# One tap matmul for two channel groups, blocks of 3 by 8, and evictions in turns

## What was changed

Blocks become 3 by 8 (patch 9 x 14 = 126). A unit is still 32 channels of two images, but its four partition blocks are now two groups by two halves of a picture. The weights of the two groups are mixed into one array, group 1 shifted by 7 places, and the normalised image of group 1 is stored shifted by 7 columns of its patch, with the 7 that fall off the end brought to the front of the patch by GpSimd (wrap). So one tap matmul makes banded weights of both groups in the same 126 partitions; DVE takes out group 0, ScalarE group 1, by a scale of 0 or 1 for each partition. Both read every bank, in turns. All transposes come after the taps, with six buffers for their copies. The features stage writes r in chunks of 6 rows, and GpSimd mixes w2. The normalisation goes by halves, ScalarE for group 0 and DVE for group 1.

```diff
-    BR, BC = 4, 6
+    BR, BC = 3, 8
# taps, TensorE
-                    for g in range(2):
-                        if k >= 2:
-                            pe.wait_ge((a_dve, a_act)[g], u * POS + (k - 1))
...
+                    if k >= APS:                 # APS = 4
+                        if k % 2 == 0:
+                            pe.wait_ge(a_act, u * POS + (k - APS + 2))
+                        else:
+                            pe.wait_ge(a_dve, u * POS + (k - APS + 1))
+                    for n, (part, r) in enumerate(terms):
+                        last = pe.matmul(aps[0:PATCH, k % APS, 0:2 * BLK], w2u[:, part, at:at + PATCH],
+                                         r[:, k, :, :].rearrange("p s n -> p (s n)"), start=(n == 0), stop=(n == 2))
+                    last.then_inc(a_ready, 1)
# DVE, each position
+                        dve.wait_ge(a_ready, u * POS + (k + 1))
+                        if k % 2:
+                            dve.wait_ge(a_act, u * POS + k)
+                        dve.tensor_scalar(cols2[:, :, :, 0, k // BC, k % BC, :], blocks_of(k % APS),
+                                          own[:, 0, POS - 1 - k:POS - k], b2u[:, 0, k:k + 1], ALU.mult,
+                                          ALU.add).then_inc(a_dve, 1)
# ScalarE, each position; then the copies of the transposes
+                    for n in range(POS):
+                        k = n ^ 1
+                        if n % 2 == 0:
+                            act.wait_ge(a_ready, u * POS + (k + 1))
+                        else:
+                            act.wait_ge(a_dve, u * POS + (k + 1))
+                        act.activation(cols2[:, :, :, 1, k // BC, k % BC, :], blocks_of(k % APS), ACT.Identity,
+                                       bias=b2u[:, 1, k:k + 1], scale=own[:, 1, POS - 1 - k:POS - k]).then_inc(a_act, 1)
...
+                    for n in range(TG):          # TG = 22
...
+                        act.activation(xt[:, c % RING_T, 4 * half:4 * half + 4, :].rearrange("p n c -> p (n c)"),
+                                       tps[0:PATCH, n % 2, :], ACT.Identity).then_inc(t_copied, 1)
+                        if after and T_FREE[0] <= n + 1 < T_FREE[0] + 4:
+                            normalise(u + 1, 0, n + 1 - T_FREE[0])
+                        if new_images(after):
+                            split(after[0], n)
+                    if after:
+                        for piece in range(4):
+                            normalise(u + 1, 1, piece)
# GpSimd, for each block row c
+                    if c > 0:
+                        pool.wait_ge(t_ready, u * TG + 2 * c)
+                    end = xnq[64:P, :, at + PATCH:at + PATCH + K1]
+                    pool.tensor_tensor(xnq[64:P, :, at:at + K1], end, msk[64:P, 0:1, 0:1].to_broadcast([64, NBC, K1]),
+                                       ALU.mult).then_inc(wrapped, 1)
# TensorE, one unit
                         taps(u, k)
-                        for s, g in transposes_after(k):
-                            transposes(u, s, g)
+                    for c in range(RING_T - 1):  # RING_T = 6
+                        transposes(u, c)
                     pe.wait_ge(a_act, u * POS + POS)
                     pe.wait_ge(a_dve, u * POS + POS)
+                    for c in range(HB):          # HB = 11
+                        products(u, c)
+                        if c + RING_T - 1 < HB:
+                            transposes(u, c + RING_T - 1)
```

More of the change, by code:

```diff
@@ L47 @@
 GC = C // GROUPS
+HB = NBR // 2
+HROWS = HB * BR
+XROWS = HROWS + 2 * HALO
+PITCH = PC * XROWS + K1
+FROWS = 2 * BR
+FCHUNKS = -(-H // FROWS)
 W2_AT = PC * (BR - 1) + BC - 1
@@ L636, in batches @@
         def batches(engine, body):
-            body(0, 0)
-            body(1, 1)
+            body(0, 0, None)
+            body(1, 1, 0)
             with engine.Fori(1, B // 2) as two:
-                body(2 * two, 0)
-                body(2 * two + 1, 1)
-            body(B, 0)
+                body(2 * two, 0, two - 1)
+                body(2 * two + 1, 1, two)
+            body(B, 0, B // 2 - 1)
         def exists(b):
@@ L678, in _, with band @@
                 pool.memset(rb[:, :, :, :, :], 0.0).then_inc(r_zeroed, 1)
+                def band(g):
+                    at = W2_AT + K1 * g
+                    return ones[:, g, at:at + PC * K1 - K1 * g].rearrange("o (i c) -> o i c", c=K1)[:, ::2, :]
+                pool.memset(ones[:, :, :], 0.0).then_inc(ones_set, 1)
+                pool.wait_ge(ones_set, 1)
+                for g in range(2):
+                    pool.memset(band(g), 1.0).then_inc(ones_set, 1)
+                pool.memset(ones[:, 1, 0:K1], 1.0).then_inc(ones_set, 1)
+                pool.wait_ge(w2_in, 16)
+                raw = w2_raw[:, :].rearrange("p (g e n) -> p g e n", e=2, n=W2_LEN)
+                last = W2_AT + PC * (K1 - 1)
+                pool.tensor_copy(w2_mix[:, :, 0:K1], raw[:, :, 1, last:last + K1]).then_inc(w2_mixed, 1)
+                pool.tensor_tensor(w2_mix[:, :, K1:W2_LEN], raw[:, :, 0, K1:W2_LEN], raw[:, :, 1, 0:W2_LEN - K1],
+                                   ALU.add).then_inc(w2_mixed, 1)
                 for b in range(B):
-                    pool.wait_ge(r_copied, (b + 1) * 4 * CHUNKS)
+                    pool.wait_ge(r_copied, (b + 1) * NBR)
                     pool.dma_start(r_dram[b], rb[:, b % 2, :, :, :].rearrange("p k r c -> p (k r c)"))\
@@ L707, in reduce, with batch @@
                     for h in range(2):
[L708 to L716, removed]
+                        rows = min(BR, H - FROWS * j - BR * h)
+                        src = rps[:, j % 4, BR * W * h:BR * W * h + W * rows].rearrange("p (i c w) -> p i w c", c=NBC, w=BC)
+                        dst = rb[:, s, 0:BC * rows, 2 * j + h, :].rearrange("p (i w) c -> p i w c", w=BC)
+                        act.activation(dst, src, ACT.Relu, bias=rbias[:, s:s + 1], scale=bsc[:, 2:3]).then_inc(r_copied, 1)
+                def batch(b, s, pair):
                     if exists(b - 1):
@@ L723, in batch @@
                         if exists(b - 1) and q > 0:
-                            for j in range(3 * q - 3, min(3 * q, CHUNKS)):
+                            for j in range(4 * q - 4, min(4 * q, FCHUNKS)):
                                 reduce(b - 1, 1 - s, j)
                         if isinstance(b, int) and (b, q) == (1, 0):
-                            act.wait_ge(w2_in, 16)
-                            act.activation(w2_hi[:, :], w2_raw[:, :], ACT.Identity).then_inc(w2_hi_done, 1)
+                            act.wait_ge(w2_mixed, 2)
+                            act.activation(w2_hi[:, :, :], w2_mix[:, :, :], ACT.Identity).then_inc(w2_hi_done, 1)
                 act.wait_ge(r_zeroed, 1)
@@ L784, in add, with norm @@
                             dve.bn_aggr(mv1[:, t, :], st[:, t, :, :].rearrange("p j s -> p (j s)")).then_inc(mean1, 1)
-                def norm(b, s):
+                def norm(b, s, pair):
                     def step(ins, n):
@@ L819, in norm, with batch @@
                     dve.wait_ge(chain1, b * CHAIN + 12)
-                def batch(b, s):
+                def batch(b, s, pair):
                     if exists(b - 1):
-                        norm(b - 1, 1 - s)
+                        norm(b - 1, 1 - s, pair)
                     for q in range(PIECES):
@@ L863, in batch @@
                     pe.wait_ge(w1_scaled, b * CT + CT)
-                    for j in range(CHUNKS):
-                        positive(pe, r_copied, b * (4 * CHUNKS) + 4 * (j - 3))
+                    for j in range(FCHUNKS):
+                        positive(pe, r_copied, b * NBR + 2 * (j - 3))
+                        n = min(FROWS * W, PX - FROWS * W * j)
                         for t in range(CT):
-                            last = pe.matmul(rps[:, j % 4, :], w1s[:, s, t, :], xs[:, s, t, N * j:N * j + N],
+                            last = pe.matmul(rps[:, j % 4, 0:n], w1s[:, s, t, :], xs[:, s, t, FROWS * W * j:FROWS * W * j + n],
                                              start=(t == 0), stop=(t == CT - 1))
@@ L912, in layer1_involution @@
         PP = POS // PARTS
-        TG = QBLK // 4
-        CG = QBR
+        TG = 2 * HB
         UNITS = PAIRS * B // 2
-        x1_half, yq_in = sem("x1_half"), sem("yq_in")
-        const_in, w2_in, xq_in = sem("const_in"), sem("w2u_in"), sem("xq_in")
+        SPLIT = 18
+        HALVES = ((0, SPLIT), (SPLIT, XROWS))
+        T_FREE = (2 * 7, TG)
+        C_SPLIT = (SPLIT - HALO) // BR
+        x1_half = sem("x1_half")
+        xq_in, yq_in = ([sem(f"{name}{h}") for h in range(2)] for name in ("xq_in", "yq_in"))
@@ L924, in layer1_involution @@
+        wrapped = sem("wrapped")
         t_ready, t_copied = sem("t_ready"), sem("t_copied")
         c_ready, c_first, c_done = sem("c_ready"), sem("c_first"), sem("c_done")
[L926 to L936, removed]
@@ L937, in layer1_involution @@
-        NEXT_YQ = 16
-        AHEAD = 3
```

(186 more changed lines are left out.)

294 lines of the change are left out of this document (131 added, 163 removed).

## The computation

```python
x = x + conv_preact_L0(gn(x))
xn = gn(x)
r  = relu(bn(einsum('bchw,oc->bohw', xn, w1) + b1))          # 128 channels
wm = einsum('bchw,oc->bohw', r, w2) + b2                     # 16 groups * 49 taps
wm = wm.reshape(b, 16, 1, 49, h, w)
xu = unfold(xn, 7).reshape(b, 16, 16, 49, h, w)
x  = x + (wm * xu + eps).sum(axis=3).reshape(b, c, h, w)
```

## The kernel as it stood

| | before |
|---|---|
| median of 3 runs (lowest to highest) | 3697.3 us (3692.88 to 3698.51) |
| profiled execution: time, span | 3692.48 us, 3690.7 us |
| granted TensorE clock, mean | 0.958 |
| PE, DVE, ACT, POOL busy, share of the span | 90%, 69%, 39%, 33% |
| tap matmuls (L1280), us in all: r_hi, r_lo | 908.6, 499.7 |
| transposes (L1266), products (L1297, two forms), us in all | 410.9, 286.6 + 69.7 |
| ACT eviction (L1113), mean | 581 ns |

### Profiler output for the unedited kernel

One profiled execution on the slowest core, in us unless ns is written; L12 is line 12 of the kernel. 1 busy time (PEld: TensorE's weight loads), 2 busy tenths in 40 slices (PEclk: granted clock), 3 DMA queues, 4 the chain that ended last, 5 costly groups with the idle time before them and its releaser, 6 DMA issues. The chain is left out here.

```text
span 3690.7 us, 100787 instructions
## 1 busy us (share of the span) xinstructions
PE 3338.2 (90%) x38192; PEld 2881.0 (78%) x38192; DVE 2550.7 (69%) x4525; ACT 1445.7 (39%) x2497; POOL 1211.4 (33%) x596
## 2 busy tenths in 40 slices
PE   5999999999999999999756759998899889989998
PEld 4888888888888888888623359997899789878898
DVE  5777777777777777776577546666566656666666
ACT  2121121211212121121156546666566656665665
POOL 3556556556656656656400010000000000000010
PEclk9999999999999999999867779999999999999999
DMA  5011020200202011000198543334333433342332
GB/s 132 21 47 37 21 63 21 67 18 21 66 18 67 21 39 45 19 20 21 64 367 318 214 130 86 92 94 121 87 89 89 131 81 89 89 133 70 92 89 76
DMA packets 134884, 310.28 MB, mean 84 GB/s; under 512 B 27040, under 2 KB 54944, under 8 KB 133536
## 3 DMA queue, kind: packets, MB, share of 16 engines
q1 hardware_dynamic: 115104, 256.94, 24.7%
q10 hardware_dynamic: 18432, 33.56, 2.4%
q0 software_dynamic: 1152, 17.30, 1.1%
HBM read 220.65 MB, written 87.06 MB: 83 GB/s over the span
## 5 line engine op out<-in xcount | busy, mean ns | idle before, releaser
L461 DVE SCALAR_TENSOR_TENSOR prod<-filt,bf,xn 128x512 f32<-128x512 f32 x1024 | 760.8, 748 | 407.0 <-PE filt L523 399.2
L1280 PE MATMUL aps<-r_hi,w2u 128*120 128x352 f32 x3072 | 908.6, 344 | 120.5 <-DVE cols L1216 53.0
L523 PE MATMUL filt<-x_hi,wf_lo 128*128 128x512 f32 x2304 | 907.0, 394 | 0.4 <-issue 0.4
L523 PE MATMUL filt<-x_hi,wf_hi 128*128 128x512 f32 x2304 | 901.4, 391 | 4.2 <-POOL x_lo L219 4.2
L523 PE MATMUL filt<-x_lo,wf_hi 128*128 128x512 f32 x2304 | 900.9, 391 | 0.0
L1216 DVE TENSOR_SCALAR cols<-aps,b2u 120x352 f32<-120x352 f32 x768 | 441.0, 581 | 361.1 <-PE aps L1280 359.6
L1113 ACT ACTIVATE cols<-aps,b2u 120x352 f32<-120x352 f32 x768 | 446.5, 581 | 587.8 <-PE aps L1280 587.6
L1280 PEld LDWEIGHTS aps<-r_hi,w2u 128*120 128x120 f32 x3072 | 545.5, 183 | 144.2 <-DVE cols L1216 69.9
L1076 POOL TENSOR_TENSOR res<-xq,ynu 128x1024 f32<-128x1024 f32 x64 | 121.7, 1902 | 1402.4 <-DMA out<-res 919.6
L285 ACT ACTIVATE fu_hi<-fused 128x512 fp32r<-128x512 f32 x128 | 81.0, 633 | 1210.1 <-DVE fused L401 1210.1
L523 PEld LDWEIGHTS filt<-x_lo,wf_hi 128*128 128x128 f32 x2304 | 433.1, 188 | 98.9
(11 more groups left out here) (126 smaller groups left out, 3299.7 us busy)
## 6 DMA issues: line engine op xcount, KB each, us to landing
yq<-y SPq DMA_DIRECT2D x384, 88.0 KB, 2.3
xn<-x SPq DMA_DIRECT2D x32, 1024.0 KB, 12.2
y<-ybuf ACTq DMA_DIRECT2D x128, 256.0 KB, 2.0
ys<-y SPq DMA_DIRECT2D x32, 1024.0 KB, 7.5
xs<-x SPq DMA_DIRECT2D x32, 1024.0 KB, 9.6
out<-res SPq DMA_DIRECT2D x256, 128.0 KB, 2.1
xq<-x SPq DMA_DIRECT2D x128, 176.0 KB, 3.1
xq<-x SPq DMA_DIRECT2D x128, 152.0 KB, 3.2
```

Source lines behind the costliest of these rows:

```text
L461: dve.scalar_tensor_tensor(prod[:, t, k, :].rearrange("p (h w) -> p h w", w=W), filt[:, (t * K0 + k) % RING, :].rearrange("p (h w) -> p h ...
L523: last = pe.matmul(dst, w(t), v(t), start=(n == 0), stop=(n == len(terms) - 1))
L1280: last = pe.matmul(aps[0:PATCH, k % 2, g, 0:2 * BLK], w2u[:, part, g, at:at + PATCH], r[:, k, :, :].rearrange("p s n -> p (s n)"), start=( ...
```

## Forecast, written ahead of the run

TensorE was taken to set each involution unit; engine terms summed to 39.5 us, taken as 40 to 41 against 44.7, saving some 135 us over 32 units and 30 at image-pair changes: 3530 us, range 3400 to 3650.

## Measured

The edit cost 28.0% of the run time.

| | before | after |
|---|---|---|
| median (lowest to highest) | 3697.04 us (3692.88 to 3698.51) | 4732.15 us (4731.52 to 4733.92) |
| ratio, 95% interval | | 1.2803 (1.2781 to 1.2825) |
| span of the profiled execution | 3690.7 us | 4730.5 us |
| mean granted TensorE clock | 0.958 | 0.846 |
| DMA queue of SyncE: bytes, share of 16 engines' span | 256.94 MB, 24.7% | 237.72 MB, 15.0% |

The account below looks back on a forecast made before the run.

Parts of the forecast that it names:

- TensorE sets the unit, and taps fall by 11.65 us: Involution stage: TensorE sets a unit's 44.7 us, and the change halves its tap matmuls, 11.65 us less a unit.
- Tap phase 15 us, bound by the evictions: Start of a unit: 24 evictions at 0.63 us, DVE and ACT waiting for each other, make 15 us, not 11.65.
- Five blocks of transposes before the first product, about 6 us: After the taps: TensorE's first five blocks of transposes wait for ACT and the GpSimd wrap, about 6 us.
- Products 10.5 + 7 + 1 us: End of a unit: six blocks with transposes 10.5 us, five set by DVE's additions and normalisation 7, last additions about 1.
- So 135 us come off 32 units and 30 us off the three changes of image pair: Involution stage: 4 to 4.5 us off each unit, some 135 us, and some 30 us where splits spread over the unit.
- the sum of 39.5: One unit: 15 + 6 + 10.5 + 7 + 1 = 39.5 us, taken as 40 to 41 with hand-overs.
- The way to slower: TensorE, busy 31 of 40 us, loses its clock, 3770 us: Involution stage: TensorE's lower clock makes a unit 47 us, the kernel about 3770 us; chance of slower 0.11.

## Looking back

### Why the prediction was wrong

The forecast was 3530 us (3400 to 3650), faster; measured were 4732 us, slower by 1035.

The step that failed is the first one, that TensorE sets the time of a unit: the prediction's sum has only engine terms, and puts the transfers at nothing without a reason. The main cause is the shape of the transfers. The change loads x and y and stores the result as two images by 16 channels, so that the slowest dimension is 2, and such a transfer uses 2 of the 16 DMA engines. The trace after shows a flat 50 to 54 GB/s at a share of 0.12 to 0.15, two packets under way at once for 91 of 98 us in which any moved, and DVE waiting 1193 us for y with TensorE behind it. With each transfer cut by image alone, so that 16 channels are outermost, the kernel took 3712.7 us: 1019 of the 1035 us are gone. Cut by rows, into as many pieces with two images outermost, it took 4786 us in a single run. Bytes explain the size: a unit moves 1120 KB of x, as much of y and 1024 KB of result (the transfers of a unit summed), 3.34 million bytes, which at 53 GB/s is 63 of the unit's 78.6 us.

The Trainium skill states it ("DMA: Bandwidth & Descriptors", section "Why a DMA increments its semaphore by 16 and not by 1"): a transfer is spread over the largest number of engines up to 16 that divides the slowest dimension of both its access patterns, and these are the lowest-numbered engines. For 2 and 32 that is 2; the share near 0.125 agrees, and so does the cut by rows, whose twice as many transfers found no other engines.

Step by step:

- *TensorE sets the unit, and taps fall by 11.65 us.* True of the kernel before. After the change the transfers set it, by the 63 us above; the prediction has no term for them and does not ask what their new access patterns do.
- *Tap phase 15 us, bound by the evictions.* The mechanism was right, the size was not: 18.6 us, measured with the transfers repaired. Of these 2.2 us pass before ScalarE's first eviction, which 24 x 0.63 left out. An eviction lasted 0.64 us on DVE and 0.665 on ScalarE instead of 0.58, and, waiting for the other engine, ScalarE's overlapped little. (ScalarE's has a scale for each partition that it did not have before; whether that made it longer no run shows.) Letting each engine evict whole positions, as many evictions without turns, brought ScalarE's 24 from 16.4 to 13.5 us and the tap phase to 15.7, and took 66 us off the kernel (3712.7 to 3646.4).
- *Five blocks of transposes before the first product, about 6 us.* Right: 6.4 us.
- *Products 10.5 + 7 + 1 us.* 20.3 us instead of 18.5. The normalisation on DVE runs beside GpSimd's start of the next result, and its largest piece takes 2.14 us where it takes 0.99 without that; starting GpSimd later took 67 us off (3712.7 to 3646.0) and brought this part to 18.8 us in the median, nearly the forecast; the rest of that gain is 1.1 us of the tap phase, where TensorE, held up less before it, was granted a higher clock in most units. The Trainium skill says that GpSimd shares its SBUF interfaces with VectorE, with contention when the DVE instruction is in a two-port mode or has two inputs in SBUF ("GPSIMD Engine Reference", section "Specifications"). The two durations agree with a contention; in which mode this operation with one input ran, no run shows.
- *So 135 us come off 32 units and 30 us off the three changes of image pair.* With the transfers repaired the unit was 45.3 us against 44.7 to 45.0 before, and the kernel 16 to 18 us slower than before: the terms above, 5.8 us over the sum of 39.5, ate the whole saving. The 30 us did not come either: the six units next to a change together took 76.5 us more than six ordinary ones before, and 81 us more with the transfers repaired; why is open. With either the turns or GpSimd's early start taken away as well the kernel is faster than before by 1.3 to 1.4%. That 3530 can be had is not shown.
- *The way to slower: TensorE, busy 31 of 40 us, loses its clock, 3770 us.* The granted clock did fall, to 0.75 in the mean of the stage, but as a consequence: it was 0.60, near the lower of its two levels (1.2 GHz), in a stretch where TensorE was busy 0.93 of 30 us, waiting behind the transfers, and with these repaired it was 0.90 over the stage, against 0.96 before. The rival had the right side for another reason, and its 3770 us lacked the cause.

### What to carry to other kernels

When a change regroups data, read the access pattern of every transfer that it touches, above all the size of the outermost dimension, before the engines' sums: a layout that merges an image index into the partitions can put 2 outermost where 32 were. Here a flat transfer rate at a small constant share of the engines, with issues that took 2 to 3 us each, was the sign that transfers were narrow, not that there was too much to move. And where one engine's work is cut so that two others read the same bank in turns, price the evictions at their full length and the hand-over (24 in 16.4 us here), not at the pace at which they overlap (24 in 13.5 us).

### What the runs showed of the hardware

- Transfers of 2 by 16 rows of 3.75 to 5.25 KB ran at 50 to 54 GB/s, and at 45 to 52 when cut into twice as many; of 16 rows, at up to 165 GB/s in a slice of 2.75 us. A packet of 5376 bytes took 207 ns in the narrow transfers and 338 ns (medians) in the wide ones, so the few engines that worked were each faster.
- With the narrow transfers queued, SyncE took 2 to 3 us to issue one, and 0.45 to 0.5 us with the wide ones: a slow issue need not be SyncE's own limit. What held it up no run shows.
- w2, whose own shape is 128 partitions, shared the queue: it landed after 17.7 us among the narrow transfers and after 3.0 us among the wide ones.
- A DVE operation of 64x1344 in SBUF took 2.14 us beside a GpSimd addition of 1.79 us, and 0.99 us without it.
- ScalarE's evictions of 126x352 each last 0.69 us, and 22 of them that wait for nobody follow each other every 0.55 us.
